# Projecting the second batch of step 0 by one-pass products, with the work around it put in another order

### Which function is being tuned?

```python
def layer(xyz, points, w_center, w_neighbor):            # called twice, with the same xyz and weights
    sq = jnp.sum(xyz * xyz, axis=1)
    d2 = sq[:, :, None] + sq[:, None, :] - 2.0 * jnp.einsum('bdn,bdm->bnm', xyz, xyz)
    _, idx = jax.lax.top_k(-d2, 8)                        # the 8 nearest of each point
    idx_t = jnp.transpose(idx, (0, 2, 1))[:, None, :, :]
    for i in range(4):
        shortcut = points
        p = jnp.where(points >= 0, points, 0.01 * points)
        g = jnp.take_along_axis(p[:, :, None, :], idx_t, axis=3)
        c = jnp.einsum('oi,bin->bon', w_center[i], p)
        gn = jnp.einsum('oi,bikn->bokn', w_neighbor[i], g)
        points = (c + gn.sum(axis=2)) / 9.0 + shortcut
    return points
```

### Which lines change?

- In step 0 batch 1 is projected by the three fp32r products that the later steps use (`first_main`, `first_mid`), with `p_hi_tile`, `p_neg_lo_tile`, `p_mid_tile`, `scale_main`, `join`, `split_hi` and `split_lo` called for step 0 as well. Batch 0 keeps its fp32 product. The banks are exchanged for that step: the mid products take the banks that the projection of batch 0 leaves, half by half, and a half of the mixing of batch 0 stands between them (`mix_half`).
- The splitting of the weights is divided: matrix 0 early, matrix 1 late in step 0's stretch, on ScalarE and GpSimd.
- The gram of batch 0 is made row by row (high, spread norms, low, mid of row 0, then of row 1), VectorE's splitting of the coordinates alternates with their mid parts, and for batch 1 row 0 comes before row 2.
- ScalarE makes `taken_bias` itself, ahead of the wait for the coordinates, and loads its function table for it there.

The diff, without the renaming of semaphores and the indices that follow from it:

```diff
-        first_proj_ps = [[bank[4], bank[5]], [bank[6], bank[7]]]
+        first_proj_ps = [bank[4], bank[5]]
         main_ps = [bank[4], bank[5]]
         mid_ps = [bank[6], bank[7]]
 
+        first_main_ps = [bank[6], bank[7]]
+        first_mid_ps = [bank[4], bank[5]]
+
         diag_ps = [bank[5], bank[2]]
-        right_ps = [[bank[6][:, 0:3 * P], bank[0][:, 0:2 * P], bank[0][:, 3 * P:4 * P]],
+        right_ps = [[bank[6][:, 0:3 * P], bank[0][:, 0:2 * P], bank[3][:, 3 * P:4 * P]],
...
+            def w_low(s):
+                pool.wait_ge(w_hi_ready, s + 1)
+                pool.wait_ge(w_ninth_ready, s + 1)
+                nc.gpsimd.tensor_tensor(w_neg_lo[:, s, :, :], w_hi[:, s, :, :].bitcast(F32), w_ninth[:, s, :, :],
+                                        ALU.subtract).then_inc(w_neg_lo_ready, 1)
+
+            def w_middle(s):
+                pool.wait_ge(w_hi_eps_ready, s + 1)
+                pool.wait_ge(w_neg_lo_ready, s + 1)
+                nc.gpsimd.tensor_tensor(w_mid[:, s, :, :], w_hi_eps[:, s, :, :], w_neg_lo[:, s, :, :].bitcast(F32),
+                                        ALU.add).then_inc(w_mid_ready, 1)
+
             nc.gpsimd.memset(ident[:, :], 0.0).then_inc(consts_ready, 1)
-            nc.gpsimd.memset(taken_bias[:, :], TAKEN_BIAS).then_inc(consts_ready, 1)
-            pool.wait_ge(consts_ready, 2)
+            pool.wait_ge(consts_ready, 1)
             nc.gpsimd.affine_select(out=ident[:, :], in_=ident[:, :], compare_op=ALU.not_equal, fill=1.0,
                                     base=0, pattern=[[-1, P]], channel_multiplier=1).then_inc(consts_ready, 1)
 
             late_keys(0)
             first_p(0)
             first_p(1)
+            w_low(0)
             late_keys(1)
+            for t in range(CT):
+                p_mid_tile(1, t, 0)
+            w_middle(0)
             add_self(0)
-            pool.wait_ge(w_hi_ready, W_COUNT)
-            pool.wait_ge(w_ninth_ready, W_COUNT)
-            for s in range(W_COUNT):
-                nc.gpsimd.tensor_tensor(w_neg_lo[:, s, :, :], w_hi[:, s, :, :].bitcast(F32), w_ninth[:, s, :, :],
-                                        ALU.subtract).then_inc(w_neg_lo_ready, 1)
-            pool.wait_ge(w_hi_eps_ready, W_COUNT)
-            pool.wait_ge(w_neg_lo_ready, W_COUNT)
-            for s in range(W_COUNT):
-                nc.gpsimd.tensor_tensor(w_mid[:, s, :, :], w_hi_eps[:, s, :, :], w_neg_lo[:, s, :, :].bitcast(F32),
-                                        ALU.add).then_inc(w_mid_ready, 1)
+            w_low(1)
             add_self(1)
...
-            def first_split_hi(b, h):
-                act.wait_ge(projected[b], h + 1)
-                nc.scalar.copy(proj_hi[b][:, tiles_of(h), :],
-                               first_proj_ps[b][h][:, :].rearrange("q (t c) -> q t c", c=C)).then_inc(hi_ready[b], 1)
+            def first_split_hi(h):
+                act.wait_ge(projected, h + 1)
+                nc.scalar.copy(proj_hi[0][:, tiles_of(h), :],
+                               first_proj_ps[h][:, :].rearrange("q (t c) -> q t c", c=C)).then_inc(hi_ready[0], 1)
...
 
             def first_parts(b, t):
                 act.wait_ge(x_loaded[b], 16)
-                nc.scalar.activation(x_over[b][:, t, :], x_sb[b][:, t, :], ACT.Relu).then_inc(x_parts_ready[b], 1)
+                up = UP if b == 1 else 1.0
+                nc.scalar.activation(x_over[b][:, t, :], x_sb[b][:, t, :], ACT.Relu, scale=up).then_inc(x_parts_ready[b], 1)
                 nc.scalar.activation(x_under[b][:, t, :], x_sb[b][:, t, :], ACT.Relu,
-                                     scale=-SLOPE).then_inc(x_parts_ready[b], 1)
...
+            def scaled_high(s):
+                act.wait_ge(w_hi_ready, s + 1)
+                nc.scalar.mul(w_hi_eps[:, s, :, :], w_hi[:, s, :, :].bitcast(F32), EPS).then_inc(w_hi_eps_ready, 1)
...
             def p_hi_tile(b, t, s):
-                act.wait_ge(p_up_ready[b], nth(s, t))
+                if s is FIRST:
+
+                    act.wait_ge(right_done[0], 3)
+                    act.wait_ge(p_ready[1], t + 1)
+                else:
+                    act.wait_ge(p_up_ready[b], nth(s, t))
                 nc.scalar.mul(p_hi[b][:, t, :], p_up[b][:, t, :], SHRINK / UP).then_inc(p_hi_ready[b], 1)
 
             def scale_main(b, h, s):
-                act.wait_ge(main_done[b], nth(s, h))
-                nc.scalar.mul(main_up[b][:, tiles_of(h), :], main_ps[h][:, :].rearrange("q (t c) -> q t c", c=C),
+                act.wait_ge(main_done[b], nth(s, h, b))
+                ps = first_main_ps if s is FIRST else main_ps
+                nc.scalar.mul(main_up[b][:, tiles_of(h), :], ps[h][:, :].rearrange("q (t c) -> q t c", c=C),
                               1.0 + EPS).then_inc(main_up_ready[b], 1)
 
             def split_hi(b, h, s):
-                act.wait_ge(proj_ready[b], nth(s, h))
+                act.wait_ge(proj_ready[b], nth(s, h, b))
                 nc.scalar.copy(proj_hi[b][:, tiles_of(h), :], proj[b][:, tiles_of(h), :]).then_inc(hi_ready[b], 1)
...
             def step(s):
 
                 slope(0, 0, s)
-                if s is FIRST:
-                    first_split_hi(1, 1)
-                else:
-                    split_hi(1, 1, s - 1)
+                split_hi(1, 1, s - 1)
...
             xyz_tiles = xyz.rearrange("b (t q) n -> b t q n", q=P)
             act.dma_start(xyz_sb[0][:, 0, N // 2:N], xyz_tiles[0, 0, :, N // 2:N]).then_inc(xyz_loaded[0][0], 16)
             act.dma_start(xyz_sb[0][:, 2, :], xyz_tiles[0, 2]).then_inc(xyz_loaded[0][2], 16)
+
+            nc.scalar.mul(taken_bias[:, :], nc.const_aps.tensor(1.0, [P, 1], F32), TAKEN_BIAS).then_inc(bias_ready, 1)
+            act.wait_ge(bias_ready, 1)
             act.wait_ge(first_loaded, 16)
             for t in range(DT):
                 act.wait_ge(xyz_loaded[0][t], 16)
                 nc.scalar.mul(xyz_hi[t], xyz_sb[0][:, t, :], SHRINK / ROOT_UP).then_inc(xyz_hi_ready, 1)
             late_grams(0)
+            copy_norm_row(0)
             scale_gram(0)
-            copy_norm_row(0)
-            scale_gram(1)
             late_right(0)
             first_parts(0, 0)
+            scale_gram(1)
             first_parts(0, 1)
             act.wait_ge(w_loaded, 16 * W_COUNT)
             ninth(0)
...
             first_parts(1, 1)
             copy_keyT(0, 3)
             high(0)
-            high(1)
+            scaled_high(0)
             late_grams(1)
             copy_norm_row(1)
+            p_hi_tile(1, 0, 0)
+            p_hi_tile(1, 1, 0)
             late_right(1)
-            act.wait_ge(consts_ready, 3)
             make_near(0, 0)
             make_near(0, 1)
             make_near(0, 2)
-            ninth(1)
+            copy_keyT(1, 1)
             make_near(0, 3)
-            copy_keyT(1, 1)
-            act.wait_ge(w_hi_ready, W_COUNT)
-            for s in range(W_COUNT):
-                nc.scalar.mul(w_hi_eps[:, s, :, :], w_hi[:, s, :, :].bitcast(F32), EPS).then_inc(w_hi_eps_ready, 1)
             copy_keyT(1, 2)
             copy_keyT(1, 3)
-            first_split_hi(0, 0)
             seed(0, 1)
+            first_split_hi(0)
             seed(0, 0)
+            first_split_hi(1)
             make_near(1, 0)
-            first_split_hi(0, 1)
+            high(1)
+            ninth(1)
             make_near(1, 1)
+            scale_main(1, 0, 0)
             seed(1, 0)
+            scale_main(1, 1, 0)
+            make_near(1, 2)
+            split_hi(1, 0, 0)
+            make_near(1, 3)
             seed(1, 1)
-            make_near(1, 2)
...
-            def first_split_lo(b, h):
-                dve.wait_ge(hi_ready[b], h + 1)
-                nc.vector.tensor_tensor(proj_lo[b][:, tiles_of(h), :],
-                                        first_proj_ps[b][h][:, :].rearrange("q (t c) -> q t c", c=C),
-                                        proj_hi[b][:, tiles_of(h), :].bitcast(F32), ALU.subtract).then_inc(lo_ready[b], 1)
+            def first_split_lo(h):
+                dve.wait_ge(hi_ready[0], h + 1)
+                nc.vector.tensor_tensor(proj_lo[0][:, tiles_of(h), :],
+                                        first_proj_ps[h][:, :].rearrange("q (t c) -> q t c", c=C),
+                                        proj_hi[0][:, tiles_of(h), :].bitcast(F32), ALU.subtract).then_inc(lo_ready[0], 1)
...
 
             def join(b, h, s):
 
-                dve.wait_ge(main_up_ready[b], nth(s, h))
-                dve.wait_ge(mid_done[b], nth(s, h))
+                dve.wait_ge(main_up_ready[b], nth(s, h, b))
+                dve.wait_ge(mid_done[b], nth(s, h, b))
+                ps = first_mid_ps if s is FIRST else mid_ps
                 nc.vector.tensor_tensor(proj[b][:, tiles_of(h), :], main_up[b][:, tiles_of(h), :],
-                                        mid_ps[h][:, :].rearrange("q (t c) -> q t c", c=C),
+                                        ps[h][:, :].rearrange("q (t c) -> q t c", c=C),
```

(204 more changed lines are left out.)

2 lines of the change are left out of this document (1 added, 1 removed).

### Where does the old version spend its time?

The page is one execution under the profiler, slowest core; times in us unless marked ns, Lnnn a source line. Parts: engine busy times, 40 slices in busy tenths (PEclk is TensorE's granted clock), DMA queues, the critical chain, the costliest instruction groups (busy, mean ns, idle before and its releaser), DMA issues.

```text
span 131.4 us, 2219 instructions
## 1 busy us (share of the span) xinstructions
PE 128.0 (97%) x777; PEld 114.0 (87%) x777; DVE 95.4 (73%) x173; ACT 90.0 (69%) x168; POOL 54.4 (41%) x57
## 2 busy tenths in 40 slices
PE   7999999999999999999999999999999999999991
PEld 2999978888899889988998899889988998899881
DVE  0496997892777977887688768876987598759701
ACT  0909998998666866776677667666766676677640
POOL 2005985895356036503650365037403740374000
PEclk9999999999999999999999999999999999999999
DMA  4998142242000000000000000000000000000044
GB/s 140 299 385 293 29 80 56 42 82 40 0 5 0 0 0 0 0 0 0 0 0 0 0 0 0 5 0 0 0 0 0 0 0 0 0 5 0 0 160 160
DMA packets 7462, 5.85 MB, mean 45 GB/s; under 512 B 4640, under 2 KB 5664, under 8 KB 7456
## 3 DMA queue, kind: packets, MB, share of 16 engines
q1 hardware_dynamic: 7168, 5.38, 13.3%
q10 hardware_dynamic: 288, 0.39, 0.9%
HBM read 3.67 MB, written 1.05 MB: 36 GB/s over the span
## 4 chain that ended last, share of the span: by engine, by line
PE 97%; DVE 0%; issue 0%; DVEq 0%
PE bank L714 43%; PE bank L655 20%; PE bank L662 10%; PE bank L609 6%; PE bank L647 5%; PE bank L615 5%; PE bank L622 3%; PE bank L745 2%; PE bank L725 1%; PE bank L641 1%; PE bank L629 1%; DVE x_sb L594 0%; DVEq L593 0%
## 5 line engine op out<-in xcount | busy, mean ns | idle before, releaser
L221 POOL TENSOR_TENSOR p_mid<-p_hi,p_neg_lo 128x512 fp32r<-128x512 f32 x28 | 36.3, 1297 | 51.1 <-DVE p_neg_lo L522 51.1
L714 PE MATMUL bank<-near,proj_hi 128*128 128x512 f32 x124 | 38.5, 392 | 0.0
L714 PE MATMUL bank<-near,proj_lo 128*128 128x512 f32 x124 | 38.2, 389 | 0.0
L522 DVE SCALAR_TENSOR_TENSOR p_neg_lo<-p_hi,p_up 128x512 fp32r<-128x512 f32 x28 | 19.4, 693 | 15.4 <-ACT p_hi L350 14.7
L350 ACT ACTIVATE p_hi<-p_up 128x512 fp32r<-128x512 f32 x28 | 17.7, 633 | 16.4 <-DVE p_up L515 16.4
L714 PEld LDWEIGHTS bank<-near,proj_lo 128*128 128x128 f32 x124 | 23.3, 188 | 5.0
L714 PEld LDWEIGHTS bank<-near,proj_hi 128*128 128x128 f32 x124 | 22.8, 188 | 4.3
L359 ACT CAST proj_hi<-xyz_sb 128x512 fp32r<-128x512 f32 x28 | 17.2, 620 | 8.7 <-DVE xyz_sb L530 8.7
L515 DVE SCALAR_TENSOR_TENSOR p_up<-bank,p_slope 128x512 f32<-128x512 f32 x28 | 19.2, 686 | 3.2 <-ACT p_slope L346 3.2
L655 PE MATMUL bank<-w_neg_lo,p_neg_lo 128*128 128x256 f32 x112 | 21.4, 283 | 0.0
L655 PE MATMUL bank<-w_hi,p_hi 128*128 128x256 f32 x112 | 21.4, 283 | 0.0
(11 more groups left out here) (62 smaller groups left out, 115.5 us busy)
## 6 DMA issues: line engine op xcount, KB each, us to landing
xyz_sb<-in_ctx_dram SPq DMA_DIRECT2D x6, 256.0 KB, 6.9
x_sb<-in_x_dram SPq DMA_DIRECT2D x2, 512.0 KB, 6.1
out_dram<-x_sb SPq DMA_DIRECT2D x3, 256.0 KB, 2.0
w_sb<-in_fside_BxSxS_dram SPq DMA_DIRECT2D x2, 256.0 KB, 6.8
xyz_sb<-in_ctx_dram ACTq DMA_DIRECT2D x1, 256.0 KB, 3.9
out_dram<-x_sb SPq DMA_DIRECT2D x2, 128.0 KB, 1.7
xyz_sb<-in_ctx_dram SPq DMA_DIRECT2D x1, 128.0 KB, 2.2
xyz_sb<-in_ctx_dram ACTq DMA_DIRECT2D x1, 128.0 KB, 2.2
```

Of the source, the lines that this page charges most:

```text
L221: nc.gpsimd.tensor_tensor(p_mid[b][:, t, :], p_hi[b][:, t, :].bitcast(F32), p_neg_lo[b][:, t, :].bitcast(F32), ALU.add).then_inc(p_mid_rea ...
L522: nc.vector.scalar_tensor_tensor(out=p_neg_lo[b][:, t, :], in0=p_hi[b][:, t, :].bitcast(F32), scalar=UP, in1=p_up[b][:, t, :], op0=ALU.mul ...
L714: mm = nc.tensor.matmul(points[b][o][:, :], part[:, m, rows(o)], near[b][:, m, :], start=False, stop=(h == 1 and part is proj_lo[b] and i ...
```

### How long did it take before?

| what | value |
|---|---|
| median of 3 executions | 133.8 us (133.77 to 135.64) |
| the profiled execution | 133.22 us, span 131.4 us, granted clock 1.00 |
| busy: TensorE, VectorE, ScalarE, GpSimd | 128.0, 95.4, 90.0, 54.4 us |
| chain that ended last | TensorE 97% of the span |
| ScalarE busy in 20 to 25 us, 25 to 30 us, 30 to 35 us | 4.79, 5.00, 4.05 of 5 us |
| VectorE busy in the same | 4.00, 4.67, 2.71 of 5 us |
| GpSimd busy in the same | 3.29, 4.86, 1.45 of 5 us |
| step 1 starts on TensorE, step 2 starts | 37.40 us, 50.45 us |

### What was predicted before the run?

TensorE was taken to bound the kernel; its 0.58 us saving was outweighed by later ScalarE and VectorE work, so step 1 would start 1.7 us late, saving included, giving 135.4 us, range 133.0 to 136.5 us.

### Faster or slower?

New time over old: 1.0223, so slower.

The changed kernel took 136.7 us in the median (136.28 to 137.46, 4 executions) against 133.79 us of the kernel before: a ratio of 1.0223, with a 95% interval of 1.019 to 1.0255. It is slower by 2.9 us. The profiled execution took 136.66 us with a span of 134.6 us, at a granted clock of 1.00, as before.

A forecast was written before the change was run, and what follows sets the result against it.

The forecast's parts named there:

- The saving on TensorE: Step 1 of the projection table, batch 1 in step 0: 24 one-pass products, 2.87 us, replace 3.45 us of fp32, removing 0.58 us.
- The reordered gram and early table load: Start of step 0: keys come earlier, but TensorE is full there, so nothing was counted.
- VectorE's two p_neg_lo: Before batch 1's second row of keys: 0.69 us each, ending VectorE 0.55 us after TensorE wants it for a transpose.
- ScalarE's cast of the last projection half: Batch 1, end of step 0: ends near 35.9 instead of 33.3 us, from 2.3 us of operations and 0.3 us waiting.
- VectorE's low part: Behind ScalarE's cast of batch 1's last projection half: follows 0.85 us later, at 36.8 us.
- The 10 mixing matmuls left: TensorE after the low part: 10 of 32 take 2.3 us; step 1 starts about 39.1 instead of 37.40 us.
- The later steps have slack on ScalarE and VectorE: Loop after step 0: the later steps should run as before, with no further loss counted.
- slower alternative: First loop pass: late ScalarE delays step 1's slope and p_hi, another 1.3 us, 136.8 us; slower by over 2%, chance 0.11.

### Why was the prediction wrong?

The main cause of the measured outcome is ScalarE's longer list of work in step 0: the kernel before with nothing but four extra ScalarE operations at the places of the two p_hi and two scale_main took 135.28 us, 1.5 us more than the 133.8 us of the kernel before, of 2.9 us that the change lost. Where executions are compared below, times are counted from TensorE's start on batch 1's coordinates (the second gram), which lay at 12.52 us in the trace before and at 13.22 us in the trace after; so counted, the four operations cost 1.6 us and the change 2.5 us. That the kernel gets slower, and by ScalarE, was predicted; the time was 136.7 us where 135.4 us was forecast, 0.2 us above the end of the range. Of the 1.3 us between them 0.5 us is the step of the loop that was put at nothing, 0.3 us the mixing, 0.4 us lies outside what is counted from the second gram, and the rest is rounding.

- **The saving on TensorE (3.45 us of fp32 products against 2.87 us of one-pass products): right as a price, of no use.** The chain left TensorE between 26 and 37.5 us, so what it did faster there only made it wait. On the price: 16 records at 0.216 us (5.18 us for 24) serve 8 matmuls in fp32, 0.43 us for one, against 0.12 us for an fp32r one (1.91 us for 16). The Trainium skill, FP8 and Floating Point Precision, TensorE Precision Notes, has true fp32 at four passes through the array. The trace's ratio is 3.6, near that and below it.
- **The reordered gram and early table load count for nothing: right.** Alone, in the kernel before, they gave a ratio of 1.0017 (0.9989 to 1.0044). Taken out of the changed kernel they left it at 136.94 us.
- **VectorE's two p_neg_lo make TensorE wait 0.55 us for keys: right in size, and it cost slightly more.** The wait in the trace was 0.51 us. With the two operations put behind the keys the changed kernel took 136.12 us, 0.7 us less from the second gram on, since the copies on ScalarE behind that wait began 0.7 us earlier.
- **ScalarE's cast of the last projection half ends 2.6 us later (four operations, 2.3 us, and 0.3 us of waiting), VectorE's low part as well: right in the sum, by luck in its terms.** Counted from the second gram, the cast starts at 22.69 us (35.91 - 13.22) instead of 20.23 us (32.75 - 12.52), 2.46 us later. The four operations take about 2.0 us of ScalarE's list, as neighbours overlap, and ScalarE waits 1.10 us for the transposes of the keys; against that, 0.40 us of waiting for marks that it had before is used up, and its norm row comes 0.25 us earlier. The low part reaches TensorE at 37.5 us, where 36.8 us was predicted, and the second gram of that execution started 0.70 us later.
- **The 10 mixing matmuls left then take 2.3 us: too small.** Their piece of the chain is 2.60 us, started again after a wait and not in an uninterrupted row. With that, step 1 starts 26.90 us after the second gram (40.12 - 13.22) instead of 24.88 us (37.40 - 12.52): 2.0 us later, where 1.7 us was predicted.
- **"The later steps have slack on ScalarE and VectorE and should run as before": wrong, and this is the step that failed.** The first pass of the loop took 13.51 instead of 13.05 us. Step 1 passes four tiles through slope, p_up, p_hi and p_neg_lo, one every 2.0 us, as VectorE takes them in a fixed order. In the kernel before the last p_hi ended at 40.21 us and the product that reads it started at 40.59 us: 0.38 us to spare. In the changed kernel the tiles come 2.5 us later and step 1 on TensorE only 2.0 us later, which uses that up: the p_hi ends at 43.41 us, the product waits for it until 43.47 us, and the four matmuls that are started again there take 0.99 us, where they took 0.67 us in the kernel before. By these rows the late tiles alone would give 2.5 - 0.38 + 0.32 = 2.4 us, an estimate, even with step 1 begun on time: they run beside the low part and the mixing that the prediction added up, and they end last. The average share of ScalarE in the loop, 8.9 of 13 us, hid this: the slack of an engine as a whole is not the slack of the chain that runs through it. The prediction had this way as its slower alternative, with 1.3 us; it cost 0.5 us.

The rows on which this rests, the last p_hi of step 1 and the product that reads it, first in the kernel before, then in the changed one (start us, us, engine, line, operation):

```profile
39.58 0.63 ACT L350 ACTIVATE p_hi<-p_up 128x512 fp32r<-128x512 f32 x1 [0.38 <-DVE p_up L515]
...
40.59 0.67 PE L655 MATMUL bank<-w_hi,p_hi 128*128 128x256 f32 x4
```

```profile
42.78 0.63 ACT L371 ACTIVATE p_hi<-p_up 128x512 fp32r<-128x512 f32 x1 [0.39 <-DVE p_up L538]
...
43.47 0.99 PE L701 MATMUL bank<-w_hi,p_hi 128*128 128x256 f32 x4
```

Of the 2.5 us from the second gram to the end, 2.0 us are the late start of step 1 and 0.5 us its first pass. By cause, the four operations alone give 1.6 us. Counted the same way, putting the three operations on the second weight matrix into ScalarE's hole of 1.10 us ahead of the copies of the keys took 0.7 us off the changed kernel, and putting VectorE's two p_neg_lo behind the keys, which shrinks that hole to 0.40 us, also 0.7 us. These shares overlap (their sum is 3.0 us): they lie on one chain that passes from VectorE's keys over ScalarE's list to step 1, and whichever part is shortened leaves the next as the limit. Of the 0.4 us between 2.5 us and the 2.9 us of the medians, 0.24 us lies outside the span, in every kernel with the new projection and in none without it; what makes it stays open, and the rest isn't assigned to a cause. Both changes together were not tried, nor was it tested whether the one-pass projection could win with all its helpers moved.

### What carries over to other kernels?

When work is moved off a saturated engine by giving its neighbours more to do, add up the neighbours' lists over that stretch and not over the whole kernel: a saving of 0.58 us on TensorE was paid with four more ScalarE operations of 0.6 us each where ScalarE had little time left. To compare traces whose start varies with the landing of transfers, count from one event behind the landings; here the end then followed one event, the second p_up of step 1, by 96.5 us in the six traced kernels in which TensorE broke at the chain behind it. Before calling a later stage slack, compare when its last input is ready with when it is read.

### What did the runs show of the hardware?

The start varies more than the effects that were sought: the second gram of eight profiled executions started between 12.52 and 15.25 us, with the same loads in the same order; five of the eight kernels had the new order of the first gram.

A VectorE operation on two SBUF operands was held up by GpSimd. With the first slope of step 1 put ahead of the last seed and the last weight operation in ScalarE's list, p_neg_lo took 1.37 us from 36.92 us while GpSimd's w_mid ran from 36.45 to 37.74 us; it takes 0.69 us alone, and it ended 0.55 us after w_mid did. In the changed kernel the last low part took 0.78 instead of 0.69 us and also ended 0.55 us after w_mid, at 37.47 against 36.92 us. The Trainium skill, SBUF — State Buffer, SBUF: two separate sides, says that a VectorE operation with two SBUF inputs and a GpSimd operation that reads SBUF take the shared port pair exclusively for a whole instruction, and the one that comes second waits; these rows agree.

The table load on ScalarE took 1.28 us at 1.87 us as it did at 3.28 us in the kernel before, and moving it ahead of the wait for the coordinates, together with the new order of the first gram, left the time of the kernel unchanged (ratio 1.0017).
